# A pipelined attention kernel: TensorE's larger pieces dealt in shares over several slots, and the rows of maxima issued by GpSimd

**Trace summary.** How to read it: one execution, slowest core, us unless ns; L and a number is a source line. 1 busy time by engine, 2 the same in 40 slices (tenths; PEclk the granted TensorE clock), 3 DMA queues, 4 the chain that set the end, 5 groups by cost and what they waited for, 6 DMA issues and landing times. The chain is left out here.

```text
span 1059.8 us, 16192 instructions
## 1 busy us (share of the span) xinstructions
PE 839.1 (79%) x4628; PEld 567.9 (54%) x4629; DVE 567.7 (54%) x1480; ACT 345.9 (33%) x725; POOL 295.7 (28%) x340
## 2 busy tenths in 40 slices
PE   6998249679689799796998998898725799999930
PEld 6886225445356456464564664554425576666620
DVE  2444527446476474572673763732259455555547
ACT  3222111035264344452552543446200233333300
POOL 1213400011021121120120211212106577777720
PEclk9999565658798788897897787878855799999975
DMA  4110072460913705408009037000050233333359
GB/s 133 40 58 2 1 91 28 52 71 1 108 16 56 86 2 87 57 21 115 12 21 122 1 59 85 20 3 21 1 178 1 70 104 99 100 100 102 98 181 335
DMA packets 48241, 72.49 MB, mean 68 GB/s; under 512 B 7728, under 2 KB 28720, under 8 KB 47920
## 3 DMA queue, kind: packets, MB, share of 16 engines
q1 hardware_dynamic: 36912, 48.61, 26.8%
q0 software_dynamic: 6912, 18.88, 5.7%
q10 hardware_dynamic: 4352, 4.20, 1.1%
HBM read 28.15 MB, written 17.83 MB: 43 GB/s over the span
## 5 line engine op out<-in xcount | busy, mean ns | idle before, releaser
L534 ACT ACTIVATE prob<-sc 128x512 f32<-128x512 f32 x320 | 183.8, 599 | 275.5 <-PE sc L868 271.3
L642 DVE CUSTOM_DVE_ANT_0 mx<-mx,causal_row 128x384 f32<-128x384 f32 (+1 forms) x256 | 155.9, 643 | 199.7 <-PE mx L845 199.5
L498 POOL TENSOR_SCALAR_AFFINE_SELECT prob<-prob 128x512 f32<-128x512 f32 x128 | 80.0, 638 | 473.7 <-ACT prob L534 473.7
L868 PE MATMUL sc<-qst,kst 50*128 50x384 f32 (+3 forms) x512 | 161.4, 411 | 54.6 <-DMA qst<-nm 39.1
L845 PE MATMUL mx<-kst,qst 48*128 48x256 f32 (+3 forms) x512 | 173.3, 429 | 20.8 <-DMA kst<-kh 13.7
L868 PEld LDWEIGHTS sc<-qst,kst 50*128 50x128 f32 x512 | 85.4, 214 | 117.7 <-issue 48.5
L845 PEld LDWEIGHTS mx<-kst,qst 48*128 48x128 f32 x512 | 92.4, 215 | 38.1 <-DVE rmax L642 15.2
L880 PE MATMUL pv<-prob,val 128*32 128x512 f32 (+3 forms) x1024 | 101.0, 546 | 0.0
L1384 PE MATMUL hp<-w,xgT 128*128 x288 | 79.9, 400 | 0.0
L1151 POOL DMA_INDIRECT y_dram<-y,goal x72 | 71.3, 990 | 30.1 <-DVE y L1313 16.7
L1146 POOL DMA_INDIRECT xg<-xf_dram,idx x72 | 72.4, 1005 | 25.1 <-issue 21.0
(11 more groups left out here) (187 smaller groups left out, 1347.2 us busy)
## 6 DMA issues: line engine op xcount, KB each, us to landing
qst<-qh SPq DMA_DIRECT2D x64, 128.0 KB, 6.1
kst<-kh SPq DMA_DIRECT2D x64, 128.0 KB, 7.5
at_rank<-y_dram SPq DMA_DIRECT2D x32, 256.0 KB, 8.0
xs<-xT_dram SPq DMA_DIRECT2D x8, 512.0 KB, 3.7
qst<-ql SPq DMA_DIRECT2D x32, 128.0 KB, 7.0
kst<-kl SPq DMA_DIRECT2D x32, 128.0 KB, 7.8
xf_dram<-yT SPq DMA_DIRECT2D x8, 512.0 KB, 2.9
w<-w_dram SPq DMA_DIRECT2D x2, 2048.0 KB, 10.9
```

Source lines behind the costliest of these rows:

```text
L498: pool.affine_select(out=blk, in_=blk, compare_op=ALU.is_ge, fill=0.0, base=0, pattern=[[0, GH], [1, P]], channel_multiplier=-1).then_inc( ...
L534: act.activation(dst, src, ACT.Exp, scale=HD ** -0.5).then_inc(exp_sb, 1)
L642: dve.tensor_tensor_reduce(mx[u % 3][:, 0:w], mx[u % 3][:, 0:w], causal_row[:, S - w:S], 1.0, NEG, ALU.add, ALU.max, rmax[:, i, v:v + 1]). ...
L868: mm = pe.matmul(bank[:, at:at + S - t * P], stacked(kst[p], v, SROWS, t * P, (t + 1) * P), stacked(qst[p], v, SROWS, t * P, S), start=Tru ...
```

**Old kernel.**

- measured, median of 3 runs (lowest to highest): 1061.79 us (1060.74 to 1064.33)
- the profiled execution's own time: 1061.94 us
- its span in the trace: 1059.8 us
- TensorE matmuls busy: 839.1 us (79%)
- VectorE busy: 567.7 us (54%)
- ScalarE busy: 345.9 us (33%)
- GpSimd busy: 295.7 us (28%)
- mean granted clock of TensorE: 0.813

**Computes.**

```python
x = _L0_conv_ref(x, ...)                      # non-local block, batch norm
t = x.reshape(8, 512, 256)
h = layernorm(t)
q, k, v = (split_heads(h @ W.T) for W in (Wq, Wk, Wv))
scores = einsum('bhsd,bhtd->bhst', q, k) / sqrt(16)
scores = where(causal, scores, -inf)
o = einsum('bhst,bhtd->bhsd', softmax(scores), v)
t = t + o.transpose(0, 2, 1, 3).reshape(B, S, D) @ Wo.T
h = layernorm(t)
cw = top2(sigmoid(h @ router_w.T)), normalised and scattered to 8 experts
t = t + sum_e cw[e] * (relu(h @ w1[e]) ** 2 @ w2[e])
```

**Patch.** Four kinds of TensorE work are cut into shares for consecutive slots: the value products (weigh) of a head group in three shares, by key tile (0, 1, then 2 and 3); each projection of queries and keys (project, keys) in two, by half of the contraction; each half of the values (values_of) and of the output projection (out_project) in two, by token tile. Each share stands behind the scores and maxima of its slot. The first half of the values, which stood whole ahead of slot 0, is dealt over slots 0 and 1 and so stands half ahead of the first score product and half behind it. The tables of slots of TensorE, ScalarE and VectorE are adapted. The copy of the values to SBUF is split over two slots of ScalarE. The four transfers of the rows of maxima go from SyncE's queue to GpSimd's, ahead of the last causal mask of the step. The number and shapes of the matmuls stay the same.

```diff
@@ -460,15 +460,6 @@
 
                         stand(sp, sc_done, NSC * b + NSC // 2, keep["passed"])
                     stack(m, 0, p)
-                if values:
-                    sp.wait_ge(nml_sb, n + 1)
-                    sp.wait_ge(nmh_sb, n + 1)
-                    for c in range(DC):
-                        for r, part in enumerate((nmh, nml)):
-                            at = 64 * c + KROWS + r
-                            sp.dma_start(qst[1 - p][at:at + 1].bitcast(F32),
-                                         part[c * HC:(c + 1) * HC, :].bitcast(F32)).then_inc(max_in, 16)
-
             run(sp, step)
             sp.wait_ge(xf_out, 16 * B)
 
@@ -489,10 +480,20 @@
                 pool.memset(kst[i][:].bitcast(F32), 1.0).then_inc(ones_sb, 1)
                 pool.memset(val[i][:], 1.0).then_inc(ones_sb, 1)
 
-            def causal(b, g):
+            def max_rows(n, i):
+
+                stand(pool, nml_sb, n + 1, keep["passed"])
+                stand(pool, nmh_sb, n + 1, keep["passed"])
+                for c in range(DC):
+                    for r, part in enumerate((nmh, nml)):
+                        at = 64 * c + KROWS + r
+                        pool.dma_start(qst[i][at:at + 1].bitcast(F32),
+                                       part[c * HC:(c + 1) * HC, :].bitcast(F32)).then_inc(max_in, 16)
+
+            def causal(b, g, units):
 
                 slot = GH * g % (2 * GH)
-                for u, t in ((4, 0), (8, 1), (8, 3), (10, 2)):
+                for u, t in units:
                     stand(pool, exp_sb, NSC * b + UNITS * g + u, keep["passed"])
                     blk = prob[:, slot:slot + GH, key_at[t]:key_at[t] + P]
                     pool.affine_select(out=blk, in_=blk, compare_op=ALU.is_ge, fill=0.0, base=0,
@@ -508,15 +509,19 @@
                         stand(pool, fn_step, 2 * ST * (f + 1), keep["passed"])
                         rsqrt(frs[:], fmv[:, :, 1], LN_EPS, fn_rs, f)
                     if attends:
-                        causal(b, g)
+                        causal(b, g, ((4, 0), (8, 1), (8, 3)))
+                    if g == NG - 1 and values:
+                        max_rows(b + 1, 1 - p)
+                    if attends:
+                        causal(b, g, ((10, 2),))
 
             run(pool, step)
 
         @block.scalar
         def _(act):
 
-            after_unit = dict(out3=2, values=4, tokens=5, out0=15, att=10, norm=19, queries0=23, queries1=24,
-                              out1=24, routed=27, keys0=30, keys1=31, out2=39)
+            after_unit = dict(out3=5, values1=5, values0=6, tokens=8, out0=15, att=12, norm=20, queries0=24, queries1=26,
+                              out1=28, routed=29, keys0=32, keys1=34, out2=39)
             def exp(b, k):
 
                 g, u = divmod(k, UNITS)
@@ -538,6 +543,12 @@
                 after(act, o_done, NG * b + g)
                 act.activation(oT[:], pv[:], ACT.Copy).then_inc(oT_sb, 1)
 
+            def value_half(n, i, u):
+
+                act.wait_ge(v_done, 2 * n + 2 - u)
+                act.activation(heads_of(val[i])[:, 2 * u:2 * u + 2, :, 0:HD],
+                               pm[u][:].rearrange("p (i h e) -> p i h e", i=2, h=H), ACT.Copy).then_inc(v_sb, 1)
+
             def split_high(m, first, c, hi):
 
                 act.wait_ge(qk_done, 2 * DC * m + first + c + 1)
@@ -550,13 +561,12 @@
                         exp(b, k)
                     if k == after_unit["out3"] and finishes:
                         out_T(f, 3)
-                    if k == after_unit["values"] and values:
+                    if k == after_unit["values1"] and values:
                         act.wait_ge(ones_sb, 4)
                         after(act, pv_done, NG * b)
-                        for u in reversed(range(2)):
-                            act.wait_ge(v_done, 2 * n + 2 - u)
-                            act.activation(heads_of(val[1 - p])[:, 2 * u:2 * u + 2, :, 0:HD],
-                                           pm[u][:].rearrange("p (i h e) -> p i h e", i=2, h=H), ACT.Copy).then_inc(v_sb, 1)
+                        value_half(n, 1 - p, 1)
+                    if k == after_unit["values0"] and values:
+                        value_half(n, 1 - p, 0)
                     if k == after_unit["tokens"] and makes:
                         for u in range(2):
                             act.wait_ge(tok_done, 2 * m + u + 1)
@@ -597,10 +607,10 @@
         @block.vector
         def _(dve):
 
-            after_unit = dict(batch_norm=2, divide2=2, stats0=8, stats1=9, moments=10, divide3=6, norm0=12, norm1=13,
-                              norm_low=20, residual0=15, residual1=16, fstats0=17, fstats1=18,
-                              fmoments=19, divide0=22, fnorm0=23, fnorm1=24, queries0=24, queries1=24,
-                              keys0=31, keys1=32, logits=36, divide1=37, maxima=37)
+            after_unit = dict(batch_norm=2, divide2=2, divide3=9, stats0=9, stats1=10, moments=11, norm0=13, norm1=14,
+                              residual0=16, residual1=18, fstats0=19, fstats1=20, norm_low=21,
+                              fmoments=21, divide0=23, queries0=24, fnorm0=24, fnorm1=25, queries1=26,
+                              keys0=32, keys1=34, logits=36, divide1=37, maxima=37)
 
             for c in range(DC):
                 dve.bn_aggr(cmv[:, c, :], keep["stats"][:].rearrange("p (b c s) -> p c b s", c=DC, s=6)[:, c]).then_inc(bn_step, 1)
@@ -760,9 +770,10 @@
         @block.tensor
         def _(pe):
 
-            after_unit = dict(out2=0, weigh3=2, values0=3, tokens=5, out3=6, weigh0=11, att=10, project0=14,
-                              project1=16, norm=18, out0=22, queries0=22, queries1=23, weigh1=24,
-                              routed=27, keys0=29, keys1=30, logits=35, out1=36, maxima=37, weigh2=38)
+            after_unit = dict(out2=0, weigh3=2, values0=4, tokens=7, out3=8, att=11, weigh0=12, project0=14,
+                              project1=16, norm=19, out0=22, queries0=22, queries1=24, weigh1=25,
+                              routed=28, keys0=30, keys1=32, logits=35, out1=36, maxima=37, weigh2=37)
+            SHARES = ((0,), (1,), (2, 3))
             pe.wait_ge(mask_sb, 1)
 
             def turn(bank, src, n):
@@ -801,35 +812,38 @@
                         mm = pe.matmul(o, part(0, p, d), part(1, q, d), start=(d == 0 and n == 0), stop=(d == DC - 1 and n == 2))
                 return mm
 
-            def project(m, w, c):
+            def project(m, w, c, d):
+
+                for n, (p, q) in enumerate(((0, 0), (1, 0), (0, 1))):
+                    mm = pe.matmul(pm[c][:], (w_hi, w_lo)[p][:, w, d, c * P:(c + 1) * P], (xhT, x_lo)[q][:, d, :],
+                                   start=(d == 0 and n == 0), stop=(d == DC - 1 and n == 2))
+                if d == DC - 1:
+                    mm.then_inc(qk_done, 1)
+
+            def keys(m, c, d, finishes):
+                if d == 0:
+                    if finishes:
+                        pe.wait_ge(xfT_sb, DC * (m - 3) + c + 1)
+                    else:
+                        pe.wait_ge(lo_sb, 2 * DC * m + c + 1)
+                project(m, 1, c, d)
+
+            def values_of(n, u, i, finishes):
+
+                if i == 0:
+                    pe.wait_ge(xlo_sb, DC * (n + 1))
+                    if finishes:
+                        pe.wait_ge(att_sb, NG * (n - 2) + 3 - u)
+                    else:
+                        pe.wait_ge(lo_sb, 2 * DC * (n + 1))
+                t = 2 * u + i
 
                 def part(i, lo, d):
-                    return (w_hi, w_lo)[lo][:, w, d, c * P:(c + 1) * P] if i == 0 else (xhT, x_lo)[lo][:, d, :]
-
-                three_passes(pm[c][:], part, (1, 0), (0, 1)).then_inc(qk_done, 1)
-
-            def keys(m, c, finishes):
-                if finishes:
-                    pe.wait_ge(xfT_sb, DC * (m - 3) + c + 1)
-                else:
-                    pe.wait_ge(lo_sb, 2 * DC * m + c + 1)
-                project(m, 1, c)
-
-            def values_of(n, u, finishes):
-
-                pe.wait_ge(xlo_sb, DC * (n + 1))
-                if finishes:
-                    pe.wait_ge(att_sb, NG * (n - 2) + 3 - u)
-                else:
-                    pe.wait_ge(lo_sb, 2 * DC * (n + 1))
-                for i in range(2):
-                    t = 2 * u + i
-
-                    def part(i, lo, d):
-                        return (xhT, x_lo)[lo][:, d, t * P:(t + 1) * P] if i == 0 else (w_hi, w_lo)[lo][:, 2, d, :]
-
-                    mm = three_passes(pm[u][:, i * D:(i + 1) * D], part, (0, 1), (1, 0))
-                mm.then_inc(v_done, 1)
+                    return (xhT, x_lo)[lo][:, d, t * P:(t + 1) * P] if i == 0 else (w_hi, w_lo)[lo][:, 2, d, :]
+
+                mm = three_passes(pm[u][:, i * D:(i + 1) * D], part, (0, 1), (1, 0))
+                if i == 1:
+                    mm.then_inc(v_done, 1)
 
             def maxima(n, p, units):
 
@@ -869,18 +883,20 @@
```

(93 more changed lines are left out.)

**Estimate beforehand.** TensorE was taken to set the pace in the attention stage, except at step boundaries, where the rows of maxima hold it up. The terms -20 - 3 + 6 - 4 gave -21 us, 1041 us, between 1020 and 1059.

**Effect.** Slower: a run takes 7.7% more time than it did.

The changed kernel took 1143.74 us in the median of four runs (1139.19 to 1146.08) against 1061.26 us; the ratio is 1.077, 95% interval 1.073 to 1.081. It is 82 us slower. The forecast was 1041 us, faster.

A forecast was written before the change was run, and what follows sets the result against it.

The forecast's parts named there:

- the wait for the rows: At the step boundary the first score product waits for the rows of maxima, 39.1 us over the kernel, on the path.
- The rows on GpSimd's own queue: At seven step boundaries, rows pass the stacking transfers and land 3 us sooner; 2.5 to 3 us saved each, about 20.
- 3 us were to come back from the clock: Behind the step boundary, less idle time may shorten the stretch at a granted clock of 0.52; 3 us counted.
- 6 us for the value products: In the attention stage, cutting a value product in three costs an estimated 0.2 us at 32 places, 6 us.
- the bad case: Rows gain nothing; 64 value-product breaks cost 0.3 us each, 19 us less some 6 of smoother flow: 1075 us; slower 0.13.
- 4 us from a smoother flow for ScalarE and VectorE: ScalarE and VectorE starve less; of 15.4 us in which score products wait for ScalarE, perhaps 4 us comes back.

**Why the prediction was wrong.**

**Main cause.** The change rewrote the tables that say behind which slot each piece stands, and that is what cost the time. With only the new tables, every piece whole and the rows of maxima (the four small transfers that a step's first score product waits for) on SyncE, the kernel took 1125.9 us (ratio 1.061), which is 64 of the 82 us lost. With every share of the change, the rows on SyncE and the old tables but for four entries it took 1057.4 us (0.995). The prediction went over the shares and the rows of maxima and gave the moved slots no term of the sum. That is the step that failed. The other 18 us came only together with the new tables: the cuts took the time from 1125.9 to 1133.6 us and the rows on GpSimd from there to 1143.7 us. With the old tables neither cost anything; why they cost with the new ones stays open.

**By what way the tables cost.** Five TensorE pieces came one or two slots nearer to the ScalarE or VectorE piece that frees their bank or makes their input: the distances went from 1, 4, 2, 2 and 2 slots to 0, 2, 1, 1 and 1. In one step of the changed kernel TensorE had six waits of 0.5 to 2.0 us for such pieces, where the kernel before had one. Call the stretch from a step's first exponential to VectorE's last low part of the keys the way to the keys. Averaged over steps 1 to 5 it grew from 52.3 to 65.1 us: TensorE's idle time in it from 3.0 to 8.0 us, its busy time from 49.3 to 57.1 us, and of that busy time the part at the lower clock, 1.2 GHz, from 12.0 to 24.0 us ("low" below).

The lower clock came behind the waits. On the way to the keys of these five steps the granted clock fell from 2.4 to 1.2 GHz twelve times, each time just behind one of the six waits (thirty waits, so not each was followed by a fall): in step 2 at 387.1, 417.8 and 434.9 us, behind waits that ended at 386.9, 416.6 and 433.2 us. The Trainium skill, page "TensorE: Matmul & The Clock Gate", section "Part 1: The HAM clock gate", says that the clock is set by how busy the engine has been recently; the comparison of a whole step agrees (idle 3.0 us with 12.0 us low, idle 8.0 us with 24.0 us low). Waits are not all of it. In the kernel before the clock fell eight times on this way, and only twice just behind its one such wait; the kernel before with the keys alone later has 3.6 us idle and 12.5 us low, all shares with the old tables 2.7 and 4.6.

The keys were moved later as well. With the old entries under slot 22 the changed kernel took 1090.7 us, with the old entries from slot 22 on 1112.1 us; of the 82 us, 53 came back with the first and 32 with the second. No single entry was tried by itself, so what each distance costs is read from the waits alone. The late slots do not need the clock for their cost: with the old entries under slot 22 only 5.3 us of the way to the keys were low, and it was still 54.0 us long, against 50.4 us with all shares and old tables.

**Why idle time at the front could not be caught up.** Behind the keys' last low part come twelve stacking transfers on SyncE, the rows and their landing, and then the next step's first exponential. In all eleven kernels measured that way took 19.2 to 20.2 us in the mean of steps 1 to 5, whatever was changed (16.7 to 19.7 us in four of the steps, 21.3 to 29.0 us in step 3). The growth of a step, 71.9 to 85.1 us, is nearly all the growth of the way to the keys. This fits a ring of the two ways: what stands ahead of the keys is paid in full, and what stands behind them is covered by the transfers. The prediction had read only the end of this ring, the wait for the rows. The ring is argued from these lengths and not shown by a run of its own: moving the keys alone by 1.7 us lengthened the step by 1.2 us (1068.1 us, ratio 1.004), which agrees and is too little to prove it.

**The rows on GpSimd's own queue were to land 3 us sooner and save 20 us, because they stood in SyncE's queue behind the stacking transfers.** Wrong in mechanism. In steps 1 to 5 of the kernel before SyncE issued the rows 0.03 to 0.28 us after VectorE had written them (3.3 us in step 0), so there was no queue to pass at the issue: in one of these steps VectorE wrote them until 343.92 us and the issue began at 343.96 us. The time went into the landing. On the kernel before, that move alone gave 1056.7 us, ratio 0.997 (0.993 to 1.000). The issue was cheap, 2.15 us for all four and not the 1 us each that was assumed, but the landing took 7.5 us in the median, and the wait for the rows fell from 39.1 to 36.1 us only. In the changed kernel the last row landed within 2.2 us of the twelfth stacking transfer in each of steps 1 to 5: beside transfers that already fill the 16 DMA engines a queue of their own did not bring the rows ahead.

**3 us were to come back from the clock behind a shorter boundary.** The boundaries, last exponential of a step to the first of the next, got longer, 54.3 to 71.9 us in all, and over the attention stage the time at the lower clock grew: busy time at 1.2 GHz went from 187 to 246 us, and the page's mean granted clock from 0.813 to 0.781.

**The cuts were priced at 6 us for the value products, 19 in the bad case.** Cut alone, the value products were busy for 109.8 us in place of 101.0, but with all shares and the old tables for 102.0 us, so the price lies between 1 and 9 us and the 6 us cannot be told from either. No time was lost by the cut, 1062.1 us (0.998); beside it the way to the keys spent less time at the lower clock, 8.5 in place of 12.0 us, and score products waited less for ScalarE. The forecast of the bad case, 1075 us by 64 breaks and rows that gain nothing, had the right sign and the wrong cause.

**4 us from a smoother flow for ScalarE and VectorE.** The mechanism held. The wait of the score products for ScalarE fell from 15.4 to 10.2 us with the value products cut alone, to 11.9 us with all shares and the old tables, and to 9.2 us in the changed kernel. With the old tables this goes with 1057.4 us, 0.5% less than before; in the changed kernel the cost of the tables is many times larger.

**What to carry to other kernels.**

A table of slots in a software pipeline is as much part of the schedule as the matmuls: when a change recuts work and also moves entries, price each moved entry by the distance between a piece and its producer on another engine, and try the cuts with the old table. Look for the ring that sets the step, here most likely first scores to keys to transfers to first scores: here what stood ahead of its transfers cost in full. Before giving a small transfer a queue of its own, compare its issue time with the end of its producer: here it was issued within 0.3 us of it, and the 7.5 us went into a landing beside another queue's traffic on full DMA engines.

**What the runs showed of the hardware that was not expected.**

- With the rows alone moved to GpSimd, its four transfers of 16 KB took 2.15 us to issue and 7.5 us in the median (1.9 to 9.7) from issue to landing. Such landings fall into stretches in which SyncE's 128 KB transfers fill the DMA engines: in step 2 of the changed kernel they were busy for 0.90 of the 17.5 us behind the keys.
- The value products of a head group, whole, took 3.41 us in one step of the kernel before and 4.00 us in the next; dealt in three shares in the changed kernel, those of one step took 1.94, 0.85 and 0.86 us, 3.65 us together. The cost of the breaks is smaller than this scatter.
- Which level of the clock TensorE gets varies a good deal between kernels with the same work: the attention stage had 137.7 us of busy time at 1.2 GHz with all shares and the old tables, 187.0 in the kernel before and 245.5 in the changed kernel. In the changed kernel all twelve falls of the clock on the way to the keys in steps 1 to 5 came just behind waits of only 0.5 to 2.0 us; with all shares and the old tables there were three falls.
